# The down product of a sandwich layer on eight cores, with one level of Strassen's scheme

### What is the reference?

```python
def _layernorm(x, axis=-1, eps=1e-5):
    m = jnp.mean(x, axis=axis, keepdims=True)
    v = jnp.var(x, axis=axis, keepdims=True)
    return (x - m) / jnp.sqrt(v + eps)
# attention: Wr[i,j] = w0[i]*dv0**(j-i), Wc[i,j] = w1[j]*dv1**(j-i) for j >= i, else 0
#            out = einsum('bes,st->bet', x, Wr + Wc) + bias
# ffn:       h = silu(x @ w_gate) * (x @ w_up); of each 4 neighbours in h the 2 largest by
#            magnitude are kept, the others set to 0; out = h_sparse @ w_down
x = x + _layernorm(attention(_layernorm(x)))      # x: (4, 4096, 2048) float32
x = x + _layernorm(ffn(_layernorm(x)))            # w_gate, w_up: 2048x8192, w_down: 8192x2048
```

### Which lines change?

The down product multiplies, for each pair of row groups, a 2x2 arrangement of blocks (two row groups, neighbouring spans of the hidden columns) by the 2x2 blocks of the down weights. Instead of the eight block products it makes seven (M1 to M7), each in 4 pieces of 64 matmuls, and does this for two pairs of groups. M7 is accumulated onto M1 and M6 onto M3 in PSUM. The sums of weight blocks are formed by VectorE, with two plain casts on ScalarE, in units 17 to 48 of the first phase: one item a unit, loaded as float32 (2 MB) and stored as seven bf16 blocks (1.75 MB). The sums of hidden blocks are formed in 16 items, 15 of them in units 17 to 63 and the last after the first phase, each loaded (2 MB) and stored (2.5 MB). The DRAM to DRAM casts of the down weights are gone. In the second phase ScalarE copies four of the products into float32 tiles, and VectorE adds or subtracts banks into them. `final` (statistics, the row factor, the residual from `yb`) stands between these adds.

```diff
+M1, M7, M4, M5, M2, M3, M6 = range(PRODS)
+NS = 4
+NP = NG // 2
+NPC = PRODS * NS
+NPB = 5
+COMB = {M7: 0, M6: 1, M1: 2, M5: 3, M2: 4}
+W0 = 17
+NWI = NCH // 2
+A_ITEMS = [(17, 0, 3), (19, 0, 4), (21, 0, 0), (23, 1, 0), (26, 0, 1), (28, 1, 1),
+           (30, 0, 2), (33, 1, 2), (37, 1, 3), (41, 1, 4), (47, 0, 5), (49, 1, 5),
+           (55, 0, 6), (57, 1, 6), (63, 0, 7), (NU, 1, 7)]
...
+        wf = AA("wf", 4 * HD, F32, R1)
+        wo = AA("wo", PRODS * HD, BF16, R1 + 16384)
+        aw = AA("aw", 7 * 4 * G, BF16, R1 + 30720)
...
+            def load_wf(k):
+                if k == 0:
+                    attention_done(y)
+                else:
+                    y.wait_ge(s_wv, k)
+                    y.wait_ge(s_wa, k)
+                y.dma_start(out=wf[:, :], in_=wd_d[k, :, :]).then_inc(d_wf, 16)
+            def store_wo(k):
+                m, r = k // 4, k % 4
+                kk = 4 * (m % 2) + r
+                y.wait_ge(s_wv, k + 1)
+                y.wait_ge(s_wa, k + 1)
+                y.dma_start(out=wdc_d[:, m // 2, :, kk * HD:(kk + 1) * HD]
+                            .rearrange("j p c -> p j c"),
+                            in_=wo.rearrange("p (j c) -> p j c", j=PRODS)
+                            ).then_inc(d_ws, 16)
+            def load_aw(n):
+                _, P, m = A_ITEMS[n]
+                if n:
+                    y.wait_ge(d_as, 32 * n)
+                hs_stored(y, d_hs, a_ready(n))
+                for a in range(2):
+                    y.dma_start(out=aw[:, 8 * G * a:8 * G * (a + 1)]
+                                .rearrange("p (s c) -> p s c", s=2),
+                                in_=hs_d[2 * P + a, 2 * m:2 * m + 2, :, :]
+                                .rearrange("s p c -> p s c")).then_inc(d_aw, 16)
...
+            def load_pb(n):
+                p, sc = n % NPC // NS, n % NS
+                b = n % NPB
+                if n >= NPB:
+                    piece_done(y, n - NPB)
+                    y.wait_ge(s_gu, 4 * (UAT[n, NSP - 1] + 1))
+                else:
+                    y.wait_ge(s_gu, NSLOT)
+                    y.wait_ge(d_ws, 16 * NWI)
+                y.dma_start(out=pb[b][:, :],
+                            in_=wdc_d[p, sc, :, :]).then_inc(d_pb[b], 16)
+            def load_pa(n):
+                P, p, sc = n // NPC, n % NPC // NS, n % NS
+                b = n % NPB
+                if p in COMB:
+                    y.wait_ge(d_as, 32 * (max(A_NUM[P, 2 * sc], A_NUM[P, 2 * sc + 1]) + 1))
+                    src = hc_d[P, COMB[p], 2 * sc:2 * sc + 2, :, :]
+                elif p == M3:
+                    src = hs_d[2 * P, 4 * sc:4 * sc + 4:2, :, :]
                 else:
-            def load_hs(g, sc):
-                y.dma_start(out=hsb[sc].rearrange("p (s c) -> p s c", s=2),
-                            in_=hs_d[g, 2 * sc:2 * sc + 2, :, :]
-                            .rearrange("s p c -> p s c")).then_inc(d_hb[sc], 16)
+                    src = hs_d[2 * P + 1, 4 * sc + 1:4 * sc + 4:2, :, :]
+                y.dma_start(out=pa[b].rearrange("p (s c) -> p s c", s=2),
+                            in_=src.rearrange("s p c -> p s c")).then_inc(d_pa[b], 16)
...
+                    if r == 2:
+                        k = u - W0
+                        if 0 <= k < NWI:
+                            store_wo(k)
+                        if 0 <= k + 1 < NWI:
+                            load_wf(k + 1)
+                    if r == 3:
+                        if u in A_AT and u < NU - 1:
+                            store_aw(A_AT[u])
+                        if u + 1 in A_AT and u + 1 < NU:
+                            load_aw(A_AT[u + 1])
...
-            def cast_wd(n):
-                blk, q = n // 4, n % 4
-                hf, sc = blk // NSC, blk % NSC
-                p.dma_start(out=wdc_d[hf, sc, :, q * 2048:(q + 1) * 2048],
-                            in_=wd_d[hf, sc, :, q * 2048:(q + 1) * 2048]
-                            ).then_inc(d_wc[blk], 16)
...
+            def evacuated(P, p, i):
+                if p == M1:
+                    if P == 0 and i < 2:
+                        t.wait_ge(s_vcp, 2 * NT)
+                    elif P == 0:
+                        t.wait_ge(s_silu, NSLOT - 3 + i // 2)
+                        t.wait_ge(s_h, NSLOT - 3 + i // 2)
+                    else:
+                        t.wait_ge(s_za, za_n(P - 1, M6, i))
+                if M7 <= p <= M2:
+                if p >= M5:
+                    t.wait_ge(s_za, za_n(P, p - 1, i))
+            def down(P, p, sc, i):
+                rt, q = i // 2, i % 2
+                n = P * NPC + p * NS + sc
                 if sc == 0:
+                    evacuated(P, p, i)
                 for c in range(8):
                     mm = t.matmul(
+                        bank[i], pa[n % NPB][:, c * G + rt * 128:c * G + rt * 128 + 128],
+                        pb[n % NPB][:, c * HD + q * 512:c * HD + q * 512 + 512],
+                        start=(sc == 0 and c == 0 and p not in (M7, M6)),
+                        stop=(sc == NS - 1 and c == 7), skip_group_check=True)
...
+            for P in range(NP):
+                for p in range(PRODS):
+                    last = P == NP - 1 and p == M6
+                    for sc in range(NS):
+                        n = P * NPC + p * NS + sc
+                        t.wait_ge(d_pb[n % NPB], 16 * (n // NPB + 1))
+                        t.wait_ge(d_pa[n % NPB], 16 * (n // NPB + 1))
+                        if last and sc >= NS - 2:
+                            continue
+                        for i in range(8):
+                            down(P, p, sc, i)
+                    if last:
+                        for i in range(8):
+                            down(P, p, NS - 2, i)
+                            down(P, p, NS - 1, i)
         @block.vector
...
+            def sum_w(k):
+                v.wait_ge(d_wf, 16 * (k + 1))
+                if k:
+                    v.wait_ge(d_ws, 16 * k)
+                b11, b12, b21, b22 = (wf[:, j * HD:(j + 1) * HD] for j in range(4))
+                o = [wo[:, j * HD:(j + 1) * HD] for j in range(PRODS)]
+                v.tensor_tensor(o[M1], b11, b22, ALU.add)
+                v.tensor_tensor(o[M7], b21, b22, ALU.add)
+                v.tensor_tensor(o[M4], b21, b11, ALU.subtract)
+                v.tensor_tensor(o[M3], b12, b22, ALU.subtract)
+                v.tensor_tensor(o[M6], b11, b12, ALU.add).then_inc(s_wv, 1)
+            def sum_a(n):
+                v.wait_ge(d_aw, 32 * (n + 1))
+                a = [aw[:, j * 4 * G:(j + 1) * 4 * G] for j in range(7)]
+                a11, a12, a21, a22 = a[0:4]
+                v.tensor_tensor(a[2 + COMB[M1]], a11, a22, ALU.add)
+                v.tensor_tensor(a[2 + COMB[M5]], a11, a12, ALU.add)
+                v.tensor_tensor(a[2 + COMB[M2]], a21, a22, ALU.add)
+                v.tensor_tensor(a12, a12, a22, ALU.subtract)
+                v.tensor_tensor(a21, a21, a11, ALU.subtract).then_inc(s_aw, 1)
+                    if r == 1 and 0 <= u - W0 < NWI:
+                        sum_w(u - W0)
+                    if r == 2 and u in A_AT:
+                        sum_a(A_AT[u])
...
+            sum_a(NA - 1)
+            def add(P, i, a, b, op):
+                c = c_tile(P, a, b, i)
+                if op == ALU.add:
+                    v.tensor_tensor(c, c, bank[i], ALU.add).then_inc(s_za, 1)
+                else:
+                    v.tensor_tensor(c, c, bank[i], ALU.subtract).then_inc(s_za, 1)
+            def stat(P, a, b, i, n):
+                v.wait_ge(s_za, n)
+                rt, c = i // 2, 2 * b + i % 2
+                o = 96 * a + 24 * rt + 6 * c
+                v.bn_stats(st6z[:, o:o + 6], c_tile(P, a, b, i)).then_inc(s_zs, 1)
+            def final(i):
+                P, a, rt = i // 8, i // 4 % 2, i % 4
                 yi = i % 2 if i < NT - 2 else i - NT + 4
+                v.wait_ge(s_zs, 32 * P + (26 + 2 * rt if a else 24))
                 v.bn_aggr(mvz[:, 2 * i:2 * i + 2],
+                          st6z[:, 96 * a + 24 * rt:96 * a + 24 * rt + 24]
+                          ).then_inc(s_zm, 1)
                 v.wait_ge(s_rz, 2 * (i + 1))
                 for c in range(2):
+                    zc = C[P][a, c][rt][:, :]
                     if c == 0:
                         v.scalar_tensor_tensor(nbz[:, i:i + 1], mvz[:, 2 * i:2 * i + 1],
                                                rz[:, i:i + 1], ncs[:, i:i + 1],
@@ -692,6 +833,37 @@
                     v.scalar_tensor_tensor(zc, zc, rz[:, i:i + 1],
                                            yb[yi][:, c * HD:(c + 1) * HD],
                                            ALU.mult, ALU.add).then_inc(s_o, 1)
+            for P in range(NP):
+                z0 = 8 * PRODS * P
+                for i in range(8):
+                    v.wait_ge(s_zc, zc_n(P, M4, i))
+                    add(P, i, 0, 0, ALU.add)
+                for i in range(8):
```

(201 more changed lines are left out.)

54 lines of the change are left out of this document (17 added, 37 removed).

### Where does the old version spend its time?

How to read it: one execution, slowest core, us unless ns; L and a number is a source line. 1 busy time by engine, 2 the same in 40 slices (tenths; PEclk the granted TensorE clock), 3 DMA queues, 4 the chain that set the end, 5 groups by cost and what they waited for, 6 DMA issues and landing times.

```text
span 2811.5 us, 30966 instructions; the slowest of 8 cores (2806.7 to 2811.5 us)
## 1 busy us (share of the span) xinstructions
PE 2675.2 (95%) x12544; PEld 1220.5 (43%) x12544; DVE 944.6 (34%) x1058; ACT 573.6 (20%) x814; POOL 161.7 (6%) x310
## 2 busy tenths in 40 slices
PE   0299999999999999999999999999999999999997
PEld 0144444444444444444444444444444444444443
DVE  6888988323232323232332323231002002002002
ACT  5787776200000000000000000000002001001002
POOL 1011000100000001100000000000000000000000
PEclk9999999999999999999999999999999999999999
DMA  9699765655676587982633625437558557556632
GB/s 179 147 191 203 159 156 122 123 92 84 113 110 95 81 143 126 134 133 47 113 60 68 107 49 84 75 113 252 208 228 289 192 213 265 216 209 248 231 150 90
DMA packets 76669, 414.68 MB, mean 147 GB/s; under 512 B 8432, under 2 KB 8432, under 8 KB 60272
## 3 DMA queue, kind: packets, MB, share of 16 engines
q0 software_dynamic: 44064, 176.70, 39.1%
q1 hardware_dynamic: 32464, 235.98, 22.9%
HBM read 489.72 MB, written 100.66 MB: 210 GB/s over the span
## 4 chain that ended last, share of the span: by engine, by line
PE 88%; ACT 4%; DVE 3%; DMA 2%; issue 2%; ACTq 0%; SPq 0%; DVEq 0%
PE ps L546 31%; PE ps L523 28%; PE ps L526 28%; DMA xt<-x 2%; ACT junk L708 1%; DVE S L602 1%; ACT junk L706 1%; DMA dvb<-dv 0%; DMA yd<-xt 0%; DVE xt L624 0%; DVE S L590 0%; DVE S L613 0%; DVE S L609 0%; ACT u L738 0%; ACT vst L767 0%
## 5 line engine op out<-in xcount | busy, mean ns | idle before, releaser
L523 PE MATMUL ps<-vT,wpk 128*128 128x512 bf16 x4096 | 1555.1, 380 | 2.9 <-ACT vT L781 2.9
L526 PE MATMUL ps<-vT,wpk 128*128 128x512 bf16 x4096 | 1555.1, 380 | 0.0
L546 PE MATMUL ps<-wdb,hsb 128*128 128x512 bf16 x4096 | 884.2, 379 | 0.0
L523 PEld LDWEIGHTS ps<-vT,wpk 128*128 128x128 bf16 x4096 | 401.4, 98 | 486.6 <-issue 6.3
L526 PEld LDWEIGHTS ps<-vT,wpk 128*128 128x128 bf16 x4096 | 401.3, 98 | 483.4 <-issue 3.0
L546 PEld LDWEIGHTS ps<-wdb,hsb 128*128 128x128 bf16 x4096 | 400.8, 98 | 483.3
L639 DVE TENSOR_TENSOR h<-sg,ps 128x512 bf16<-128x512 f32 x256 | 175.6, 686 | 986.0 <-ACT sg L794 983.7
L794 ACT ACTIVATE sg<-ps 128x512 f32<-128x512 f32 x256 | 152.4, 596 | 1305.2 <-PE ps L526 1304.8
L840 DVE BATCH_NORM_STATS2 st6z<-zb 128x6 f32<-128x512 f32 x64 | 43.2, 690 | 688.5 <-ACT zb L822 688.4
L448 POOL DMA_DIRECT2D wpk<-gu x208 | 110.4, 536 | 1636.8 <-PE ps L526 1554.5
L822 ACT COPY zb<-ps 128x512 f32<-128x512 f32 x64 | 37.0, 583 | 712.0 <-PE ps L546 712.0
(11 more groups left out here) (56 smaller groups left out, 731.5 us busy)
## 6 DMA issues: line engine op xcount, KB each, us to landing
wdb<-wdc SPq DMA_DIRECT2D x64, 2048.0 KB, 8.6
wpk<-gu POOLq DMA_DIRECT2D x208, 512.0 KB, 13.0
hsd<-h SPq DMA_DIRECT2D x64, 512.0 KB, 8.2
wdc<-wd POOLq DMA_DIRECT2D x64, 512.0 KB, 22.1
hsb<-hsd SPq DMA_DIRECT2D x32, 1024.0 KB, 11.0
xt<-x SPq DMA_DIRECT2D x16, 1024.0 KB, 12.7
yd<-xt SPq DMA_DIRECT2D x16, 1024.0 KB, 9.6
yb<-yd POOLq DMA_DIRECT2D x16, 1024.0 KB, 19.8
```

The lines of the kernel that those rows point to most:

```text
L523: t.matmul(gp[q % 3], wp[:, 256 * k:256 * k + 128], mv, start=(k == 0), stop=(k == KT - 1), skip_group_check=True)
L526: mm = t.matmul(pp[q % 3], wp[:, 256 * k + 128:256 * k + 256], mv, start=(k == 0), stop=(k == KT - 1), skip_group_check=True)
L546: mm = t.matmul(z, hsb[sc][:, c * G + rt * 128:c * G + rt * 128 + 128], wdb[n % NWB][:, c * HD + q * 512:c * HD + q * 512 + 512], start=(s ...
```

### How fast was the old version?

| | |
|---|---|
| time, median of 3 runs | 2812.84 us (2812.65 to 2813.61) |
| the profiled execution, span of its slowest core | 2811.5 us |
| spans of the 8 cores | 2806.7 to 2811.5 us |
| TensorE busy (matmul) | 2675.2 us, 95% |
| VectorE busy | 944.6 us, 34% |
| ScalarE busy | 573.6 us, 20% |
| chain that ended last | TensorE 88%, ScalarE 4%, VectorE 3%, DMA 2% |
| mean granted TensorE clock | 0.997 of full speed |

### Faster or slower?

Slower: a run takes 5.6% more time than it did.

The kernel with the change takes 2969.53 us, median of 4 runs (2963.68 to 2974.98), against 2813.23 us before: 1.0556 times as long (95% interval 1.0544 to 1.0569). The profiled execution spans 2971.2 us. Some later runs, of the kernel before and of the variants, fell in a disturbed state of the chip, with one half of it at a lower clock; all ratios and medians here are of undisturbed runs.

What follows compares the result with a forecast made beforehand. TensorE was taken to bound both phases: 2812.8 - 110.5 (fewer matmuls) + 9 (waits at the first pair's end) + 2 (one more add) + 10 (late DMA blocks) = 2724 us, range 2702 to 2775.

Steps and rivals of the forecast that it cites:

- The saving on TensorE: Down product, second phase: 3584 matmuls instead of 4096, 512 fewer at 0.216 us each on the path, -110.5 us.
- The +2 us forecast for one more add at the end: End of the kernel: one more add than before, put at +2 us.
- those waits at the end of the first pair: Second phase: `final` of the third row tile stands ahead of the adds of banks 6 and 7; TensorE waits some 9 us.
- the sums' work fits beside the path: First phase: weight and hidden sums some 6 us each; VectorE works at most some 21 us of a 27.6 us unit.
- the DMA term: Around units 30 to 40: demand 100 to 115%, a late block holds VectorE, then TensorE; +10 us, possibly +50.
- The strongest way to end slower: DMA overload starves VectorE 4 us or more in all 32 weight-sum units, about 2841 us; slower overall given 0.05.

### Why was the prediction wrong?

Forecast were 2724 us (2702 to 2775), a gain of 89 us; measured were 2969.5 us, a loss of 156. The main cause: in the first phase, the float32 weight blocks for the new sums land late, VectorE stands before them and holds up the products behind them in its list, and TensorE waits for the banks. They are late because the DMA engines are full (busy for 0.94 of the 1100 us with the weight sums, before 0.61), and the largest part of that is the store of the weight sums, whose seven rows of 2 KB per partition lie 8 MB apart in DRAM. With the stores alone left out the kernel took 2740.4 us, with the products 4 KB further apart, and nothing else changed, 2850.0 us.

Point by point:

- The saving on TensorE was right: 3584 down matmuls instead of 4096, 110.5 us forecast. The second phase, to the end of the span, went from 900 to 822 us, 78 us less. The rest went to waits and the clock after them: 19.2 us for VectorE's adds at the end of the first pair of groups, 7.0 us for one late hidden piece, which wasn't foreseen, and some 11 us because matmuls after these waits ran at the lower clock (784.4 us busy for 3584, where 0.216 us each would be 774). The +2 us forecast for one more add at the end did not come: from the last matmul's start to the end of the span it took 12 us, before 16.
- For those waits at the end of the first pair 9 us were forecast, and the mechanism was the forecast one: a late `yb` in a `final` step ahead of the adds, with 19.7 us to landing (median). But only one such step was seen, the one ahead of banks 6 and 7. VectorE stood before `yb` in five (12.5, 12.8, 10.5, 10.0 and 2.4 us, from 2504 to 2577 us), and TensorE waited three times: 5.1 us for bank 2, 11.0 for bank 4 and 3.1 for bank 6.
- That the sums' work fits beside the path was right: with all sums computed and their traffic left out (one load and one store kept) the first phase ended 4 us later than before, and the kernel took 2732.1 us.
- The step that failed is the DMA term. The demand on the DMA engines was put at 100 to 115% at the worst place, and the price at +10 us, possibly +50; it was 238 us in the first phase, 197 of waits and some 38 of slower matmuls. Two things were wrong in it. The rate: the new traffic was costed at the 380 GB/s of the few stores of before, and the hardware queue ran at 270 from 600 to 1700 us. From 622.0 to 1726.7 us the weight sums followed each other at 35.6 us, where a unit of before takes 27.6. With the DMA engines busy for 0.94 of that time, a unit needed 33.5 us of all 16 engines, 22.2 for the hardware queue and 11.2 for the software queue: 121% of 27.6 us. And what an overload means: a demand over the engines' time in a stretch of hundreds of us was treated as latency that slack takes up, though 115% of a unit, the upper end of the estimate itself, is 4 us too many in every such unit. Prefetch of the gate and up weights could take up a shift in time, but the block for a sum was asked for only one unit ahead, so each unit grew to what the DMA engines needed.
- The strongest way to end slower, VectorE starved by the DMA overload in all 32 units of weight sums, was the right mechanism with too low a price: 4 us a unit gave 2841 us; the trace shows 8 us a unit (35.6 against 27.6).
- No row of before showed the price of the store's layout. The distance stood in the kernel: the scratch tensor has one outer index per product, so the seven rows of a partition lie one product apart, 4 * 128 * 8 * 1024 * 2 bytes, exactly 8 * 1024 * 1024. Of the 156 us lost, 119 came back when that distance alone was changed by 4 KB. With each item stored in rows of 14 KB in one stretch 169 us came back, and the kernel took 2800.9 us, 0.4% less than before; with rows of 2 KB in one stretch it took 2836.9 us.

Two rivals fell. That load, sum and next load through one buffer are too long a chain by themselves: with the stores left out and this chain kept the loads landed in 14.2 instead of 24.2 us and the loss was gone. That VectorE's work was too much: with all of it in place, and only the loads and stores of the weight sums left out, the kernel took 2732.1 us. The hidden sums' traffic adds to the overload (2858.0 us without it), but less for its bytes than the weight store. Not settled: why a distance of 8 MB is dear inside DRAM, and whether the hidden sums' stores, whose products lie 4 MB apart, pay the same price; no run changed their layout. With the best layout 61 us remain to the 2740.4 us without the stores. The bytes themselves are the likely cause, but the DMA engines were busy for only 0.88 of 600 to 1700 us there, and each load of a weight block was issued behind a store on the same queue, into the only buffer. No run changed that order or gave the sums a second buffer.

### What carries over to other kernels?

Sum the bytes of a stretch against the rate that such transfers reach under load, and where the demand passes the engines' time, charge the excess to every unit in full, unless the transfers can be moved to a stretch with room. Work put on an in-order engine also puts its DMA waits in front of everything behind it, however short the work is. Before writing a scratch tensor with one outer index per product, look at the distance between what one DMA writes side by side: a large power of two can cost more than the arithmetic saved (here 119 us against the 78 us that the second phase got shorter), and a pad of 4 KB is a small edit.

### What was not expected of the hardware?

A pad of 4 KB on a distance of 8 MB cut the landing of a 1.75 MB store from 17.4 to 10.6 us and the kernel by 119 us, with the same packets. Rows of 2 KB against 14 KB, each item in one stretch, made hardly any difference to the rate of the queue: 53,485 packets carried 200.0 MB in 56.0% of 1100 us, 28,924 packets 200.2 MB in 55.4%. The kernel with the long rows is still 36 us faster by the medians, and what makes this is open. In the second phase, loads of the weight pieces from rows of 2 KB landed in 9.7 us by the median and those from rows of 16 KB in 8.3 us, and TensorE's phase was no longer for it (806 us from the last gate and up matmul to the end of the span, against 822).
